# The shared expert of the recurrence stage as split products, with changes to weight loading and to the first attention batch

## The edit

In the recurrence stage the shared expert's gate, up and down weights, its inputs and its hidden layer are split into a high part (rounded to F32R) and a low part (the difference, F32R); every product becomes high*high, high*low and low*high, added up in one bank. ScalarE casts the high parts, GpSimd subtracts the low parts of inputs and of three of four hidden blocks, VectorE that of the last block. The high parts of the weights lie in the room of the low parts of experts 4 to 6, and those of the inputs in that of expert 7. The order of work of all engines within a turn changes, and the reciprocal is cut in two. The routed weights of experts 0 to 3 are loaded in turns 0 to 2, those of experts 4 to 7 after the stage's last down product. In the first routed stage GpSimd subtracts the second piece of each low part. In the first attention batch the units alternate between two pairs of score banks, GpSimd subtracts the shared weights' low parts, and VectorE merges the first batch.

```diff
+    ROUTED_LOADS = (range(0, 1), range(1, 2), range(2, LATE0))
...
+        hT_parts = [m.sb(f"hT_{z}", [P, M0, T], F32R) for z in ("high", "low")]
+        wg_low = m.under("wg_low", [P, KC, S0], F32R)
...
+        wg_high, wu_high, wd_high, xnT_room = (c.wgu0_low[:, LATE0 + n] for n in range(E0 - LATE0))
...
+                    if isinstance(b.i, int) and b.i < len(ROUTED_LOADS):
+                        routed_weights(ROUTED_LOADS[b.i])
...
-                for n, name in enumerate(("w_gate0", "w_up0")):
-                    for e in range(E0):
...
+                sp.wait_ge(down_s, TJ * B)
+                for e in range(LATE0, E0):
...
                 def gate_up(b, n):
                     pe.wait_ge(freed, FB0 * b.i + n + 1)
-                    for w, col in ((wg, 0), (wu, T)):
...
                         for k in range(KC):
-                            ins = nc.tensor.matmul(ffn_ps[n % 2][:, col:col + T], w[:, k, n * P:(n + 1) * P],
-                                                   xnT[:, k, :], start=(k == 0), stop=(k == KC - 1))
+                            nc.tensor.matmul(out, high[:, k, cut], xnT_parts[0][:, k, :], start=(k == 0), stop=False)
+                            nc.tensor.matmul(out, low[:, k, cut], xnT_parts[0][:, k, :], start=False, stop=False)
+                        if n == 0 and col == 0:
+                            pe.wait_ge(xn_low_s, 2 * b.i + 2)
+                        for k in range(KC):
+                            ins = nc.tensor.matmul(out, high[:, k, cut], xnT_parts[1][:, k, :], start=False, stop=(k == KC - 1))
...
                 def down(b, j):
...
-                        ins = nc.tensor.matmul(ffn_ps[j][:], hT[:, k, j * P:(j + 1) * P], wd[:, k, :],
-                                               start=(k == 0), stop=(k == M0 - 1))
+                        ins = product(nc, ffn_ps[j][:], [part[:, k, j * P:(j + 1) * P] for part in hT_parts],
+                                      [wd_high[:, k, :], wd_low[:, k, :]], k == 0, k == M0 - 1)
...
                 def turn(b, one, two, after):
+                    if two:
+                        gate_up(two, M0 - 1)
                     if one:
                         post_y(one)
                     if two:
-                        gate_up(two, M0 - 1)
                         for j in range(TJ):
                             down(two, j)
+                    if one:
+                        post_xn(one)
+                        logits(one)
+                        gate_up(one, 0)
                     if after:
                         pre(after)
                     if one:
-                        post_xn(one)
-                        logits(one)
-                        for n in range(M0 - 1):
-                            gate_up(one, n)
-                            if n == 1:
-                                ranks(one)
+                        gate_up(one, 1)
+                        ranks(one)
+                        gate_up(one, 2)
...
+                def inputs_low(b):
...
+                def hidden_low(b, n):
...
-                def inverse(b):
+                def inverse(b, some):
...
# VectorE's turn
-                    q_sums(b)
+                    if two:
+                        hidden(two, M0 - 1)
+                    if one:
+                        residual(one)
+                    if two:
+                        last_low(two)
+                    if one:
+                        norm_post(one)
                     if not b.last:
...
-                    if two:
-                        hidden(two, M0 - 1)
-                    if one:
-                        residual(one)
-                        norm_post(one)
+                    q_sums(b)
...
# first routed stage, GpSimd
+                def gate_up_low(e):
+                    pool.wait_ge(high_s, STEPS * e + 2)
+                    low_part(nc.gpsimd, e, 1).then_inc(pool_low_s, 1)
...
# first routed stage, ScalarE
+                        if t.i + 1 == LATE0:
+                            act.wait_ge(c.late0_in, 16 * 2 * (E0 - LATE0))
...
# attention
+            def banks_of(b, u):
+
+                return ffn_pair if b.first and u % 2 else score_ps
...
+                        elif not b.first:
                             scores(b, u + 1)
+                        elif u < UNITS - 2:
+                            scores(b, u + 2)
```

More of the change, by code:

```diff
@@ L600, in turn @@
                     if b.third:
+                        hidden_high(b.before().before(), M0 - 2)
                         tanh_gate(b.before().before(), M0 - 1)
+                        hidden_high(b.before().before(), M0 - 1)
+                    if not b.first:
+                        norm_post(b.before())
+                        post(b.before())
                     if not b.last:
@@ L615, in turn @@
                     if not b.first:
-                        for n in range(1, M0 - 1):
-                            tanh_gate(b.before(), n)
+                        tanh_gate(b.before(), 2)
+                        hidden_high(b.before(), 1)
+                    if b.first:
+                        weights_high()
                 act.wait_ge(time_s, 4)
@@ L663, in turn @@
                 def turn(b):
+                    if not b.first:
+                        norm2.pool(nc, pool, b.before())
                     if not b.last:
@@ L666, in turn @@
                     if not b.first:
-                        norm2.pool(nc, pool, b.before())
+                        inputs_low(b.before())
                     if b.third:
                         scatter(b.before().before())
+                    numerator(b)
                     if not b.last:
                         undrift(b.after())
-                    numerator(b)
-                    if not b.last:
                         values(b.after())
+                    if not b.first:
+                        for n in range(M0 - 1):
+                            hidden_low(b.before(), n)
+                    if b.first:
+                        pool.wait_ge(w_high_s, 2)
+                        nc.gpsimd.tensor_tensor(wu_low[:], wu[:], wu_high, ALU.subtract).then_inc(wu_low_s, 1)
                 nc.gpsimd.iota(time_no[:], [[1, T]], base=0, channel_multiplier=0,
@@ L867, in turn @@
                         hidden(one, 0)
+                    inverse(b, slice(0, KC // 2))
+                    if one:
+                        hidden(one, 1)
+                    inverse(b, slice(KC // 2, KC))
                     quotient(b)
                     if one:
-                        for n in range(1, M0 - 1):
-                            hidden(one, n)
+                        hidden(one, 2)
+                    if b.first:
+                        weights_low()
                 for ins in (v.tensor_scalar(w_up[:], c.w[:], 0.0, None, ALU.max), v.tensor_scalar(w_down[:], c.w[:], 0.0, None, ALU.min)):
@@ L1452, in turn @@
                         transpose(b, u)
[L1453 removed]
+                        if u == UNITS - 1:
+                            if not b.last:
+                                scores(b.after(), 0)
+                        elif not b.first:
                             scores(b, u + 1)
[L1455 to L1456 removed]
+                        elif u < UNITS - 2:
+                            scores(b, u + 2)
                         if u and u % 2 == 0:
@@ L1475, in _ @@
                 scores(FIRST, 0)
+                scores(FIRST, 1)
                 turns(pe, B, turn)
@@ L1552, in turn @@
                     exps(b, 0)
+                    if b.first:
+                        exps(b, 1)
                     for u in range(UNITS):
@@ L1762, in turn @@
                         probs(b, u)
-                        if u < UNITS - 1:
-                            maxima(b, u + 1)
+                        if u + 1 + b.first < UNITS:
+                            maxima(b, u + 1 + b.first)
                         elif not b.first:
@@ L1771, in turn @@
                             norm_pre(b.after())
-                        if b.first:
-                            split_weights(u)
-                        else:
+                        if not b.first:
                             if u == 0:
@@ L1799, in _ @@
                 dve.wait_ge(init_s, 3)
+                dve.wait_ge(x_in[0], 16 * (1 + K0))
+                for k in range(K0):
+                    wait(dve, merged, k)
+                    v.tensor_tensor(x[0][:], x[0][:], y0[:, k], ALU.add).then_inc(merged, 1)
                 norm_pre(FIRST)
                 maxima(FIRST, 0)
+                maxima(FIRST, 1)
                 turns(dve, B, turn)
```

137 lines of the change are left out of this document (107 added, 30 removed).

## The computation

```python
x = x + jnp.tanh(g_xattn[0]) * _L0_xattn_ref(16, 256, 512, w, u, _layernorm(x), ctx_2048)   # WKV recurrence
x = x + jnp.tanh(g_ffn[0])   * _L0_ffn_ref(_layernorm(x), ...)      # 8 experts of width 256, top 2
x = x + jnp.tanh(g_xattn[1]) * _L1_xattn_ref(_layernorm(x), ctx_2048, ctx_2048)  # 16 heads of 32
x = x + jnp.tanh(g_ffn[1])   * _L1_ffn_ref(_layernorm(x), ...)      # 64 experts, top 6

# in _L0_ffn_ref, for every token:
shared = silu(xf @ sh_gate.T) * (xf @ sh_up.T) @ sh_down.T          # 512 x 512 each
sgate = sigmoid(xf @ se_gate_w.T)
return routed + sgate * shared
```

## The kernel as it stood

| | us |
|---|---|
| median of three runs | 2378.22 |
| profiled execution, its own time | 2381.57 |
| its span in the profile | 2379.8 |
| TensorE busy (PE) | 2027.6, 85% |
| VectorE busy (DVE) | 1305.0, 55% |
| GpSimd busy (POOL) | 820.9, 34% |
| ScalarE busy (ACT) | 747.6, 31% |

### Profiler output for the unedited kernel

How to read it: one execution, slowest core, us unless ns; L and a number is a source line. 1 busy time by engine, 2 the same in 40 slices (tenths; PEclk the granted TensorE clock), 3 DMA queues, 4 the chain that set the end, 5 groups by cost and what they waited for, 6 DMA issues and landing times. The chain is left out here.

```text
span 2379.8 us, 39196 instructions
## 1 busy us (share of the span) xinstructions
PE 2027.6 (85%) x11962; PEld 1447.6 (61%) x11963; DVE 1305.0 (55%) x3012; ACT 747.6 (31%) x2176; POOL 820.9 (34%) x823
## 2 busy tenths in 40 slices
PE   1888889896799999469999999999999878788786
PEld 0666666674577777347777777777777643333332
DVE  5788877874544444256666767666667622112111
ACT  2232232312322222145554545554455211111110
POOL 4555555542243333302433433333433232112111
PEclk9999999988899999759999999999999989888888
DMA  8222222222133333312111111122212259999995
GB/s 277 80 78 82 80 79 80 88 98 76 54 98 104 100 100 103 136 59 106 64 63 63 62 62 62 62 81 78 90 62 89 93 204 354 348 351 350 346 348 176
DMA packets 129901, 314.56 MB, mean 132 GB/s; under 512 B 33346, under 2 KB 41538, under 8 KB 121604
## 3 DMA queue, kind: packets, MB, share of 16 engines
q1 hardware_dynamic: 102772, 260.64, 31.5%
q0 software_dynamic: 26880, 52.68, 7.7%
q10 hardware_dynamic: 144, 0.03, 0.0%
HBM read 253.13 MB, written 62.33 MB: 133 GB/s over the span
## 5 line engine op out<-in xcount | busy, mean ns | idle before, releaser
L1506 ACT ACTIVATE attn_pr<-attn_score_ps,attn_nmax 128x128 f32<-128x128 f32 (+1 forms) x512 | 208.0, 418 | 215.4 <-DVE attn_nmax L1649 215.4
L1609 POOL DMA_INDIRECT list<-attn_pair,attn_pos x192 | 191.7, 998 | 73.3 <-issue 61.1
L327 PE MATMUL attn_ffn_ps<-attn_xnT_high,attn_wgu_high 128*128 128x256 f32 x704 | 208.7, 296 | 8.6 <-DVE attn_hT_low L1741 6.9
L327 PE MATMUL attn_ffn_ps<-attn_xnT_low,attn_wgu_high 128*128 128x256 f32 x704 | 200.0, 284 | 0.0
L327 PE MATMUL attn_ffn_ps<-attn_xnT_high,attn_wgu_low 128*128 128x256 f32 x704 | 199.9, 284 | 0.0
L299 POOL TENSOR_SCALAR attn_norm_var_eps<-attn_norm_mean_var 128x2 f32<-128x2 f32 x32 | 7.9, 247 | 505.4 <-DVE attn_norm_mean_var L293 505.4
L1897 POOL DMA_INDIRECT out<-routed_ym,routed_place x32 | 50.2, 1568 | 348.5 <-DVE routed_ym L2060 280.9
L1649 DVE TENSOR_REDUCE attn_nmax<-attn_score_ps 128x2 f32<-128x256 f32 (+1 forms) x256 | 130.5, 551 | 69.7 <-PE attn_score_ps L1353 68.8
L966 POOL DMA_INDIRECT y<-routed_ys,first_ffn_pair x72 | 74.0, 1027 | 229.0 <-DVE routed_ys L1114 229.0
L1363 PE MATMUL attn_tr_ps<-ident,attn_pr 128*128 128x128 f32 x768 | 118.9, 295 | 37.9 <-ACT attn_pr L1506 37.6
L509 PE MATMUL wkv_ffn_ps<-wkv_xnT,wkv_wg 128*128 128x256 f32 x512 | 147.5, 439 | 0.0
(11 more groups left out here) (278 smaller groups left out, 5046.7 us busy)
## 6 DMA issues: line engine op xcount, KB each, us to landing
second_ffn_room<-in_w_gu SPq DMA_DIRECT2D x32, 1408.0 KB, 27.2
routed_wgu_a<-in_w_gu SPq DMA_DIRECT2D x16, 1408.0 KB, 25.2
routed_wgu_b<-in_w_gu SPq DMA_DIRECT2D x16, 1408.0 KB, 27.9
wkv_x<-in_x SPq DMA_DIRECT2D x32, 512.0 KB, 3.8
second_ffn_room<-y SPq DMA_DIRECT2D x32, 512.0 KB, 5.4
second_ffn_room<-in_w_down SPq DMA_DIRECT2D x32, 512.0 KB, 25.2
wkv_vT<-in_ctxT SPq DMA_DIRECT2D x16, 512.0 KB, 4.2
xn<-wkv_xn SPq DMA_DIRECT2D x16, 512.0 KB, 3.1
```

Source lines behind the costliest of these rows:

```text
L327: ins = nc.tensor.matmul(out, a[i], b[j], start=start and n == 0, stop=stop and n == 2)
L1506: nc.scalar.activation(pr[u % 2][:, a, j:2 * j + 1, :].rearrange("p k t -> p (k t)"), score_ps[:, a, KEYS[j]], ACT.Exp, bias=nmax[u % 2][: ...
L1609: nc.gpsimd.indirect_dma_start(io["list1"], bass.IndirectOffsetOnAxis(ap=pos[b.s][:, j, k:k + 1], axis=0), pair[b.s][:, j, k, :], None, bo ...
```

## Expected

The prediction took TensorE to set the recurrence's pace, though not alone, with VectorE the limit after the change. It summed 46 + 10 + 8 - 4 = 60 us saved, giving 2318 us, range 2285 to 2348.

## Measured

The kernel now needs 1.0% more time.

The changed kernel took 2399.93 us (median of ten runs, 2392.65 to 2403.55) against 2375.77 us for the kernel before (ten runs): a ratio of 1.0103, 95% interval 1.0084 to 1.0123. It is about 24 us slower, where 60 us less were forecast. The profiled execution took 2390.62 us with a span of 2388.9 us, so it lies some 9 us under the median of its own kernel; I compare stages, not the two spans.

The account below looks back on a forecast made before the run.

Parts of the forecast that it names:

- a part of 8 us: First routed stage and recurrence start: residual load not queued, first merge on VectorE, shared low parts, perhaps 8 us saved together.
- 4.3 us of TensorE's work: Recurrence turn: split products replacing the shared expert's f32 products take 2.9 + 1.4 = 4.3 us off TensorE.
- VectorE becomes the limit, I put the turn at about 29.3 us: Recurrence turn: TensorE's 24.3 us fall below VectorE's 26.7, so the turn goes from 32.2 to about 29.3 us.
- the 46 that this turn stood for: Recurrence stage: 2.9 us saved in each of 16 turns, 46 us.
- GpSimd as a rival: Recurrence: GpSimd's subtractions hold up VectorE's, turn about 33 us, late weights stall; about 2405 us; slower overall given 0.05.
- The other half of that rival: Fifth expert: the late weights stall it for 15 us.
- The small terms: Outside the steady turn: attention about 10 us saved, other parts perhaps 8 saved, weight splitting and late weights about 4 lost.
- the 4 that was booked: Splitting the shared weights and the late 4 MB of weights: cost about 4 us together.
- not by 10: First attention batch: second pair of score banks and splitting off VectorE save 1.3 us in eight units, about 10 us.

## Afterwards

### Why the prediction was wrong

**What made the kernel slower.** The forecast booked a small gain, a part of 8 us, for sharing the low parts of the first routed experts' weights with GpSimd. It was the main cause of the measured loss. GpSimd takes 2.4 us for a piece that VectorE subtracts in 1.22, and it does it behind an indirect DMA that waits for the scaled output. In one tile it starts at 603.5 us, where VectorE had started both pieces at 600.9, and is ready at 605.8, where VectorE had both ready at 603.2. TensorE's waits for low parts grew from 16.6 to 35.9 us and the stage from 395.8 to 418.3 us. Not all of it is waiting: over six of these tiles, which took 72.6 us instead of 54.3, the waits make 12.8 us, and another 5.4 us are TensorE's gate and up products behind them, which ran for longer at half rate (granted clock from 580 to 700 us 0.81 instead of 0.90). With only this part back on VectorE the stage took 397.8 us and the kernel 2371.4 us, 28.6 less than with the change and the same as before (ratio 0.9992, 0.9972 to 1.0012). So the other parts of the change together brought nothing clear of noise. The price of the piece could have been read before, where a two-input operation of 1020 elements took GpSimd 2349 ns and one of 1024 VectorE 1218 ns (after the bar: busy us in all, mean ns of one):

```profile
L651 POOL TENSOR_TENSOR first_ffn_down<-first_ffn_down 128x1020 f32<-128x1020 f32 x7 | 16.4, 2349 | 0.0
L1104 DVE TENSOR_TENSOR first_ffn_wgu_low<-first_ffn_wgu,routed_wgu_high 128x1024 fp32r<-128x1024 f32 x16 | 18.8, 1218 | 12.6 <-ACT routed_wgu_high L1068 12.6
```

Its place could have been read too: VectorE did not have too much to do there, it was the last link of a chain, and a part of that link was given to an engine that starts later and takes twice as long. The Trainium skill, "GPSIMD Engine Reference", section "Performance versus the Vector engine", has a two-input add of 2048 elements at 4497 ns on GpSimd against 2293 on VectorE, a factor of 1.96; this trace agrees, with 2388 ns against 1216 for 1024 elements.

**TensorE's work in the recurrence.** The forecast took 4.3 us of TensorE's work off each turn. That three split products of 256 columns take 0.36 us was right at full clock, 0.12 us apart in the trace after; but the f32 product that they replace was put at 0.45 us, with the end of the last one counted in, where its two records start 0.216 us apart, 0.43 for a product. By such starts the work saved is about 3.6 us a turn, an estimate from both traces. More was lost as the forecast took rates of full clock for a kernel that would wait more. The granted clock fell from 0.93 to 0.83, and TensorE's busy time in 122 us fell from 108.4 to 103.7 us, 1.4 us a turn, not 4.3. In one turn the rate halved twice, each time after waits of 0.3 to 1.4 us. Alone this cost the recurrence little: with idle products put ahead of the waits the clock stood at 1.00 and the turn was still 31.2 us, 0.6 less. That a low clock does not by itself keep the turn long is seen in the kernel with work taken from three engines, which ran at 0.80 with a turn of 28.0 us. What the clock would give together with another relief was not run.

**The step that failed: "VectorE becomes the limit, I put the turn at about 29.3 us".** The turn was 31.8 us against 32.0 before, so of the forecast's 60 us nearly all of the 46 that this turn stood for did not come. The forecast compared sums of busy time, 24.3 us on TensorE and 26.7 on VectorE, and added some waiting. VectorE was busy about 27 us, close to what was said, but no engine's busy time sets the turn: it is a set of loops in which an engine hands on to the next. One goes through VectorE: hidden block 0, the two halves of the reciprocal (3.33 us each), quotient, residual and statistics, then the norm over GpSimd and ScalarE, transposes, logits and the first gate product, then hidden block 0 again. The second goes through TensorE's four gate and up products and the last hidden block, which VectorE now works off ahead of the residual. The third goes through GpSimd: norm, low parts of the inputs, scatters, numerator, undrift, then exponentials and first y on ScalarE and back. I read these loops from the timelines, and no run shows them one by one; what the runs show is what each relief gives. Leaving out a third of the shared expert's products cut the turn to 30.8 us, though TensorE was busy for 4.4 us less in it; leaving out the new subtractions cut it to 30.8; taking 3.1 us from the reciprocal to 30.5; leaving out products and reciprocal work together to 30.3; and all three together to 28.0, with 2326.65 us for the kernel in its one execution. That single reliefs help at all, and help less than they remove, fits loops that share links, such as the norm and the first gate product; how long each loop is stays open. Moving half of the reciprocal into VectorE's wait of 3.2 us changed nothing (31.9 us), the wait came back at the next hidden block.

**GpSimd as a rival.** The strongest way to the other side that was named, that GpSimd's subtractions hold up the turn to 33 us, had the mechanism in part: without them the turn was 1.0 us shorter. GpSimd's subtractions were held up more than they held up: two of them took 5.25 us beside VectorE's scans, and in the first routed stage one of twice the size took 2.4 us. The Trainium skill, "SBUF — State Buffer", section "SBUF: two separate sides", says that a VectorE operation with two inputs in SBUF and a GpSimd operation that reads SBUF share a port pair, which the one that starts first holds for its whole instruction while the other waits. The trace agrees: a step of two elements on GpSimd took 2.02 us under a scan of 2.26 us, and 0.19 us elsewhere. That step took 2.15 us under a scan in the kernel before as well, so it is no part of what the change cost. The other half of that rival, a stall of 15 us at the fifth expert for the late weights, did not happen. The 2405 us of this rival lie near the 2399.9 measured by chance, as the turn did not grow at all and the loss came from the subtractions in the first routed stage, which this rival did not name.

**The small terms.** The first quotient started 5.1 us earlier and the first residual, whose load no longer stands behind 8 MB of weights, at 53.4 instead of 56.2 us. The second quotient came 2.9 us later than before, so the first turn, with the splitting of the shared weights in it, grew by 8 us, twice the 4 that was booked for it and the late weights together. In attention the time from the routed stage's last scaled output to the first low down product fell by 3.7 us (136.6 to 132.9), not by 10. Why not more was not tested.

### What to carry to other kernels

A busy share near the turn's length on one engine does not say that the next engine's busy time is the new turn; follow one value round the turn and add up what it passes through, engine by engine, and do so for every order of work that the change introduces. Work moved to an idle engine costs nothing only if its result is not the next thing that somebody waits for: ask when it starts there, behind what, and how long it takes there. When relief of any one engine shortens a turn by a third of what it removes, more than one way round limits it, and a test with two or three reliefs at once tells more than any single one. A wait ahead of TensorE can cost more than its own length, as the products behind it may run at half rate: read their starts too.

### What the hardware showed that I had not expected

TensorE's granted clock fell to 0.50 in a turn after waits of 1.39 and 0.77 us around 403 us, and again after waits of 0.70, 0.95 and 0.32 us between 411 and 417 us, and the products behind them ran 0.21 us apart instead of 0.12 (256 columns) and 0.43 instead of 0.23 (512 columns), in a stage where TensorE was busy for 85% of the time. With 56 unused bf16 products of 256 columns a turn placed ahead of the waits, the granted clock of a 122 us stretch went from 0.83 to 1.00.

VectorE's work stretches GpSimd's small steps as much as its large ones: steps of two elements of the norm took 2.02 us beside a scan of 2.26 us and 1.03 beside a two-input operation of 1.22 us, instead of about 0.2, and they stand on the way from the statistics to the normalised input in every turn. The kernel before has them too, with 2.15 and 0.99 us.
